# First layer norm: VectorE centres, TensorE scales while it turns

**Profiler page.** The page is one execution under the profiler, slowest core; times in us unless marked ns, Lnnn a source line. Parts: engine busy times, 40 slices in busy tenths (PEclk is TensorE's granted clock), DMA queues, the critical chain, the costliest instruction groups (busy, mean ns, idle before and its releaser), DMA issues.

```text
span 73.1 us, 1157 instructions; the slowest of 8 cores (71.5 to 73.1 us)
## 1 busy us (share of the span) xinstructions
PE 67.9 (93%) x415; PEld 58.2 (80%) x415; DVE 55.6 (76%) x105; ACT 36.1 (49%) x68; POOL 7.6 (10%) x17
## 2 busy tenths in 40 slices
PE   4995599999999999999999999999999999999950
PEld 1323389999898999899999989898888888888940
DVE  1078479787786999999979769699899996378730
ACT  6201495847719797967649195817324702004000
POOL 4024001900000000000000000000000001803600
PEclk9999999999999999999999999999999999999999
DMA  0869999999999999999999972000000000000052
GB/s 0 212 159 250 316 285 291 314 327 305 289 364 313 339 346 317 279 334 341 349 305 316 243 175 76 1 0 0 0 0 9 0 0 0 0 0 0 0 215 72
DMA packets 5189, 13.05 MB, mean 179 GB/s; under 512 B 576, under 2 KB 832, under 8 KB 5056
## 3 DMA queue, kind: packets, MB, share of 16 engines
q1 hardware_dynamic: 5184, 12.98, 57.6%
HBM read 12.46 MB, written 0.52 MB: 178 GB/s over the span
## 4 chain that ended last, share of the span: by engine, by line
PE 84%; DMA 9%; SPq 1%; DVE 1%; ACT 1%; issue 0%
PE sum_bank L435 32%; PE gu_bank L457 31%; DMA gu_raw<-first 9%; PE gu_bank L595 8%; PE gu_bank L542 7%; PE gu_bank L476 3%; PE sum_bank L476 2%; SPq L266 1%; PE turn_bank L442 1%; DVE out_sb L825 1%; PE turn_bank L520 1%; ACT gu_w L324 1%; PE gu_bank L442 0%; PE turn_bank L512 0%
## 5 line engine op out<-in xcount | busy, mean ns | idle before, releaser
L457 PE MATMUL gu_bank<-xT_hi,gu_w 128*128 128x256 f32 x128 | 18.7, 280 | 0.0
L457 PEld LDWEIGHTS gu_bank<-xT_hi,gu_w 128*128 128x128 f32 x128 | 16.9, 188 | 0.4
L435 PE MATMUL sum_bank<-down_w,hT 128*128 128x512 f32 x60 | 15.4, 392 | 0.0
L435 PEld LDWEIGHTS sum_bank<-down_w,hT 128*128 128x128 f32 x60 | 10.8, 188 | 1.9
L677 DVE TENSOR_TENSOR gu_w<-gu_raw,gu_w 128x1024 fp32r<-128x1024 f32 (+1 forms) x9 | 10.7, 1191 | 1.8 <-ACT gu_w L337 1.8
L435 PE MATMUL sum_bank<-fuse_w,rT 128*128 128x512 f32 x42 | 10.4, 395 | 0.0
L457 PE MATMUL gu_bank<-xT_lo,gu_w 128*128 128x256 f32 x64 | 10.0, 279 | 0.0
L337 ACT ACTIVATE gu_w<-gu_raw 128x1024 fp32r<-128x1024 f32 (+1 forms) x9 | 9.2, 1024 | 0.0
L435 PEld LDWEIGHTS sum_bank<-fuse_w,rT 128*128 128x128 f32 x42 | 7.7, 188 | 1.5
L457 PEld LDWEIGHTS gu_bank<-xT_lo,gu_w 128*128 128x128 f32 x64 | 8.6, 188 | 0.0
L316 ACT ACTIVATE xT_hi<-turn_bank 128x256 fp32r<-128x256 f32 (+1 forms) x4 | 2.0, 488 | 12.9 <-PE turn_bank L442 12.9
(11 more groups left out here) (78 smaller groups left out, 89.0 us busy)
## 6 DMA issues: line engine op xcount, KB each, us to landing
gu_raw<-pairs SPq DMA_DIRECT2D x9, 512.0 KB, 11.4
third_raw<-thirds SPq DMA_DIRECT2D x11, 256.0 KB, 11.2
gu_raw<-first SPq DMA_DIRECT2D x4, 256.0 KB, 7.1
q_val<-q_w SPq DMA_DIRECT2D x1, 1024.0 KB, 11.0
gu_raw<-tail SPq DMA_DIRECT2D x2, 448.0 KB, 12.7
gu_raw<-branch SPq DMA_DIRECT2D x1, 515.5 KB, 9.0
X<-x SPq DMA_DIRECT2D x2, 256.0 KB, 3.5
q_zero<-q_zeros SPq DMA_DIRECT2D x1, 256.0 KB, 11.8
```

Source lines behind the costliest of these rows:

```text
L435: mm = pe.matmul(ps, a, b, start=(first and j == 0), stop=(last and j == len(pairs) - 1))
L457: mm = pe.matmul(gu_bank[s % GU_BANKS][:, half * T:(half + 1) * T], gu_w[:, s % GU_SLOTS, part, col:col + P], xT[:, k, :], start=(first an ...
```

**Starting point.**

| what | value |
|---|---|
| time, median of 3 runs | 74.39 us |
| profiled execution, its own time | 74.89 us |
| its span, slowest core (core 2) | 73.1 us |
| spans of cores 0 to 7 | 72.0, 72.4, 73.1, 71.9, 72.5, 71.5, 72.4, 72.7 us |
| mean granted TensorE clock, all cores | 0.995 to 1.000 |
| busy: TensorE / VectorE / ScalarE / GpSimd | 67.9 (93%) / 55.6 (76%) / 36.1 (49%) / 7.6 us (10%) |
| chain that ended last | TensorE 84%; DMA of the first weights (gu_raw<-first) 9% |

**Computes.**

```python
x = hidden_states                       # 4 x 512 x 512, fp32
n = _layernorm(x)                       # (x - mean) / sqrt(var + 1e-5)
up, delta = n @ up_w.T, n @ gate_w.T - local_point
out = up @ local_approx_output.T
for m in 1..6:                          # powers of delta over m!
    out += (delta**m / m! * up * (keep if m > 4 else 1)) @ fuse_weight[m].T
out += (silu(n @ ffn_gate_w.T) * (n @ ffn_up_w.T)) @ ffn_down_w.T
x = x + out
w = (qweight - zeros) * scales          # 512 x 512, groups of 32
return x + _layernorm(x) @ w.T + bias
```

**Patch.** VectorE no longer multiplies by 1/std in the first norm. It centres each whole tile right after that tile's statistics. GpSimd, after each 1/std, multiplies the identity by it, row by row, into a diagonal matrix (128x128 fp32, one for each tile). TensorE's three turns of the first norm, eight blocks in all, become fp32 matrix products of the centred block with that diagonal in place of transposes with the identity, so a block comes out turned and scaled. A turn now waits for the centring of its whole tile and for its diagonal. The second norm is turned as before.

```diff
--- before.py
+++ after.py
@@ -108,6 +108,7 @@
         out_sb = sb("out_sb", [P, TILES, H], F32)
         bias_sb = sb("bias_sb", [P, H], F32)
         ident = sb("ident", [P, P], F32)
+        scaled_ident = sb("scaled_ident", [P, TILES, P], F32)
         warm = sb("warm", [P, P], BF16)
         x1_sum = sb("x1_sum", [P, TILES], F32)
         x1_mean = sb("x1_mean", [P, TILES], F32)
@@ -150,6 +151,7 @@
         mean_ready = sem("mean_ready")
         var_eps_ready = sem("var_eps_ready")
         rstd_ready = sem("rstd_ready")
+        scaled_ready = sem("scaled_ready")
         xhat_ready = [sem(f"xhat_ready{n}") for n in range(2)]
         turned = [sem(f"turned{n}") for n in range(2)]
         xT_hi_ready = [[sem(f"xT_hi_ready{n}{p}") for p in range(len(turns))]
@@ -292,8 +294,12 @@
                 pool.tensor_tensor(rstd[:, n:n + 1], var_eps[:, n:n + 1], minus_half[:, :], ALU.pow) \
                     .then_inc(rstd_ready, 1)
 
+            pool.wait_ge(ident_ready, 1)
             for i in range(TILES):
                 inv_std(i)
+                pool.wait_ge(rstd_ready, i + 1)
+                pool.tensor_scalar(scaled_ident[:, i, :], ident[:, :], rstd[:, i:i + 1], None, ALU.mult) \
+                    .then_inc(scaled_ready, 1)
             pool.wait_ge(gu_loaded[BRANCH_STEP], 16)
             pool.tensor_copy(lp[:, :], gu_raw[:, BRANCH_STEP, POINT:DISCOUNT]).then_inc(point_copied, 1)
             pool.tensor_scalar(minus_disc[:, :], gu_raw[:, BRANCH_STEP, DISCOUNT:RAW_W], -1.0, None, ALU.mult) \
@@ -437,10 +443,16 @@
 
             def turn(n, p):
                 i, k0, ks, bank = (FIRST, SECOND)[n][p]
-                pe.wait_ge(xhat_ready[n], p + 1)
+                pe.wait_ge(xhat_ready[n], (i if n == 0 else p) + 1)
+                if n == 0:
+                    pe.wait_ge(scaled_ready, i + 1)
                 for k in range(ks):
-                    mm = pe.transpose(bank[:, k * P:(k + 1) * P], xhat[:, i, (k0 + k) * P:(k0 + k + 1) * P],
-                                      ident[:, :])
+                    cols = slice((k0 + k) * P, (k0 + k + 1) * P)
+                    if n == 0:
+                        mm = pe.matmul(bank[:, k * P:(k + 1) * P], xhat[:, i, cols], scaled_ident[:, i, :],
+                                       start=True, stop=True)
+                    else:
+                        mm = pe.transpose(bank[:, k * P:(k + 1) * P], xhat[:, i, cols], ident[:, :])
                 mm.then_inc(turned[n], 1)
 
             def warm_up(n, columns=WARM_COLUMNS):
@@ -769,20 +781,16 @@
                 dve.tensor_tensor(q_split[:, 1, ks, :], q_val[:, ks, :], q_split[:, 0, ks, :].bitcast(F32),
                                   ALU.subtract).then_inc(q_lo, 1)
 
-            def first_norm(p):
-                i, k, ks, _ = FIRST[p]
-                dve.wait_ge(rstd_ready, i + 1)
-                cols = slice(k * P, (k + ks) * P)
-                dve.tensor_scalar(xhat[:, i, cols], X[:, i, cols], mean_var[:, i, 0:1], rstd[:, i:i + 1],
-                                  ALU.subtract, ALU.mult).then_inc(xhat_ready[0], 1)
+            def centre(i):
+                dve.tensor_scalar(xhat[:, i, :], X[:, i, :], mean_var[:, i, 0:1], None, ALU.subtract) \
+                    .then_inc(xhat_ready[0], 1)
 
             dve.memset(warm[:, :], 1.0).then_inc(warm_set, 1)
             dve.memset(h_tail[:, :, TAIL_GATES:2 * P], 0.0).then_inc(pad_set, 1)
             for i in range(TILES):
                 dve.wait_ge(x_loaded[i], 16)
                 stats(i, i)
-            for p in range(len(FIRST)):
-                first_norm(p)
+                centre(i)
             split_turned(0, 0)
             for k in range(2):
                 near_split(k)
```

**Forecast.** Bound: on each core, whichever comes last, the turned tiles or the first weights. From profiled spans of 73.1 and 72.0 us, the slowest core was to lose 0 to 1.2 us, likeliest 0.5, giving 74.9 us, range 74.3 to 75.9.

**Outcome.** Change in run time: +1.7%.

| | kernel before | changed kernel | ratio, 95% interval |
|---|---|---|---|
| median time, first comparison | 75.28 us | 75.38 us | 1.0166, 1.0098 to 1.0234 |
| median time, repeated | 74.26 us | 75.12 us | 1.0113, 1.0087 to 1.0139 |
| profiled execution, its own time | 74.89 us | 75.11 us | |
| spans of the 8 cores in it | 71.5 to 73.1 us | 72.7 to 73.3 us | |

The medians include disturbed runs and the ratios do not, so the ratios count. The changed kernel is slower by 1.1% in the repeat and 1.7% in the first comparison; the two intervals share 1.0098 to 1.0139, about 0.7 to 1.0 us.

What follows compares the result with a forecast made beforehand.

Steps and rivals of the forecast that it cites:

- A later first product moves the end by as much: After the first product TensorE works without real gaps, so any delay there moves the kernel's end equally.
- Tile 0 can be turned from about 6.05 instead of 6.6: First norm, tile 0: scaled identity ready about 0.4 us after 1/std at 5.56, so turning starts at 6.05 us.
- at about 7.8, 0.2 us later than before: First norm, tile 1: second 1/std slips from 6.97 to about 7.35; with scaling, turning can start at about 7.8 us.
- 0.25 us each: TensorE's eight fp32 products: the lower assumed price of a block, against about 0.13 us for a transpose.
- the lower case: Blocks at 0.25 us each: tile 1 ends 0.2 + 0.45 = 0.65 us later, mostly hidden on core 2, not core 0.
- Centring tile 0 first delays the second statistics: VectorE's 0.55 us centring of tile 0 precedes the second statistics (0.2 us slack), delaying second 1/std to about 7.35.
- Most of it hidden behind weights on core 2: Of tile 1's 0.65 us delay, most vanishes on core 2, whose first product waits for weights until 9.01 us.
- The sum: Whole kernel: the slowest core loses 0 to 1.2 us, likeliest 0.5; within 2% given 0.85.
- The upper end of 1.2: Largest loss in us forecast for the slowest core, from profiled spans of 73.1 (core 2) and 72.0 us (core 0).
- its dearer one: Blocks at 0.43 us: first product at 9.8 us, 0.8 us late on core 2 and 1.8 on core 0.
- the way to "slower" that it named: Blocks at 0.43 us plus GpSimd scaling over 0.6: first product about 2 us late, 76.2 us; slower by over 2%: 0.12.
- the upper price of a block: TensorE's fp32 products of the first norm at 0.43 us a block, within two to four times a transpose.

**Why the prediction was wrong.**

The main cause of the measured outcome is that the last turn ahead of the first gate and up product starts later and lasts longer. All offsets here count from the start of the first statistics.

- It starts later because it waits for the second diagonal. GpSimd makes the second 1/std in 0.74 us and then the 128x128 diagonal in 0.61, and the turn follows 0.14 us behind. It started at 4.17 us instead of 3.48, on cores where no transfer was late.
- It lasts longer because an fp32 product occupies TensorE for 0.22 us a block where a transpose took 0.10: 0.89 us for four blocks in place of 0.41.

Together the first product came at 5.06 us instead of 3.89, 1.17 later. With the centring alone (no factor 1/std in the result) it came at 3.43, and the time was 0.3% shorter than before. With the fp32 products added it came at 4.23 (+0.80), and with the diagonals added to that at 5.06 (+0.83). In time these two steps were 0.7 and 0.8 points, which makes the loss of 1.1%, about 0.8 us. The two costs overlap in part. With the centring and the diagonals but transposes for products, the first product came at 4.56: there the diagonals cost 1.13 us, and the products add only 0.50, because tile 0's slower turns run while TensorE would otherwise wait for the second diagonal.

The time rises by less than 1.17 us because most cores of the kernel before were held back by a late second tile or late weights. In its profile the eight first products came at 3.89 to 5.18 us, 4.42 on average; in the changed kernel's at 5.06 to 5.58, 5.13 on average. The difference, 0.71 us, is near the 0.8.

Point by point:

- "A later first product moves the end by as much": right. From the second chunk on, the span was 60.6 to 60.9 us on every core of every kernel but one, which had 61.05.
- "Tile 0 can be turned from about 6.05 instead of 6.6", and tile 1 "at about 7.8, 0.2 us later than before": wrong, and this is the step that failed. The forecast priced a diagonal at 0.4 us with the handing over, from a fill of an equal tile that took 0.29, and 0.45 for tile 1. From the end of the first 1/std to the first turn it took 0.86 us: 0.10 until the scaling began, 0.62 for it, 0.14 until the product. For tile 1 it took 0.84. GpSimd also made the first 1/std in 0.65 us where the forecast took 0.55. So the first turn came at 2.76 us, against 2.22 forecast and 2.48 in the kernel before where the second tile was in time, and the last turn at 4.17, against 3.97 forecast. The forecast also compared with core 2 of the kernel before, whose last turn was at 3.78 behind a late second tile; with both tiles in time it was at 3.48. What was to be 0.2 us later was 0.7 later there, and 0.5 on core 0 (3.67 before). The Trainium skill, in GPSIMD Engine Reference, section Performance versus the Vector engine, gives a two-input addition of 2048 fp32 columns as 1.96 times slower on GpSimd than on VectorE. The trace agrees in direction with a larger factor, for other and smaller work: VectorE centred 128x512 in 0.48 us, 0.9 ns a column, and GpSimd needed 0.61 us for 128x128, 4.8 ns a column.
- The price of a block, "0.25 us each" in the lower case: near, 0.22 measured, and 0.43 was far off. No row of the kernel before had such a product, so this was a guess between two to four times a transpose, which was itself put at 0.13 us and took 0.10. The extra for the last turn, 0.45 us forecast, was 0.48. The Trainium skill's FP8 and Floating Point Precision, section TensorE Precision Notes, gives a true fp32 product four passes; at 128 columns and 2.4 GHz that is an estimate of 0.21 us, and the trace agrees with its 0.22, although it shows only two records for a block.
- In the lower case only the last turn's extra was counted, since tile 0 was thought to be early enough to absorb its own: right for the changed kernel, by luck. Tile 0 was not early. Its slower turns cost nothing because the last turn had the second diagonal to wait for: with transposes in place of products it started at the same 4.18 us. Where nothing made the last turn wait, tile 0's blocks did count: with the fp32 products put alone into the kernel before they passed 0.32 us on to the last turn, and the loss was 0.72 us to the first product and 0.95% in time.
- "Centring tile 0 first delays the second statistics", and with them the second 1/std: the delay is real and its effect was misjudged. The second statistics started at 1.41 us instead of 1.02, and the second 1/std at 2.59 instead of 2.19. With the centring alone this did no harm and the kernel was 0.3% faster: the turn of tile 1 no longer needs 1/std or VectorE's three scaling passes, and it started at 2.95 us instead of 3.48. In the changed kernel the second 1/std is back on the path. But the first diagonal kept GpSimd busy until 2.62 us, so by these numbers statistics ahead of the centring would have started the second 1/std hardly earlier; no run shows it.
- "Most of it hidden behind weights on core 2": true of the two profiles, where core 2's first product came at 5.18 us before and 5.06 after and its span grew by only 0.1 us, and wrong as a forecast of the time. It took one core's wait in one execution for a property of the kernel. In the changed kernel no core's first product waited for weights, and the time still rose by 0.8 us.
- The sum, 0.5 us and a forecast of no change: the loss of about 0.8 us was inside the forecast's 0 to 1.2 us, but it was called no change although it was clear of noise. The upper end of 1.2 does not follow from the forecast's own cases: its dearer one gives 73.9 us on core 2 and 73.8 on core 0, 0.8 above 73.1. That the measured loss equals this is luck, since that case had 0.43 us a block. Of the way to "slower" that it named, one half came true, a scaling of over 0.6 us (0.62), and the other, the upper price of a block, did not. The profiled times, 74.89 and 75.11 us, differ by less than the ratios say; one execution of each is too little to read a 1% change from.

What is not separated: whether another maker of the diagonal, or fewer dummy products in front of the turns, would have kept the gain of the centring. Neither was tried. Nor was a kernel with the diagonals and the centring behind both statistics.

**What to carry to other kernels.**

Before moving a scaling from VectorE into TensorE's operand, price both ends of the move: a plain fp32 product of a 128x128 block held TensorE 2.2 times as long as a transpose here, and making the operand on GpSimd put a new wait of 0.86 us behind 1/std. When work passes through engines in series, removing it from one shortens the path only if what replaces it is shorter; add up the chain from input to first consumer, for every tile, and look for the tile whose chain ends last. And read the slack behind a DMA from all cores, not from the slowest one of one execution.

**What the runs showed of the hardware.**

- A 128x128 fp32 product with 128 columns appears as two MATMUL and two weight load records (16 for 8 blocks). Each weight load took 0.19 us against 0.14 for a transpose, and the block occupied TensorE for 0.20 to 0.22 us in place of 0.10, at a granted clock of 1.00.
- GpSimd's multiplication of 128x128 fp32 by a value per partition took 0.62 and 0.61 us, twice its 0.29 us fill of a tile of that size. The first ran beside VectorE's statistics and centring, the second from 7.65 us on, when the second centring had ended at 7.12, so VectorE's work made no difference to it.
- GpSimd's power of 128 single values took 0.55 us where VectorE's statistics ran beside it, and 0.64 to 0.74 where VectorE's centring or scaling pass ran beside it. The cause was not tested.
